# The experts' down projection: its last 64 rows split into rounded parts and remainders, stacked, and multiplied in two one-pass products

**Profiler page.** The page is one execution under the profiler, slowest core; times in us unless marked ns, Lnnn a source line. Parts: engine busy times, 40 slices in busy tenths (PEclk is TensorE's granted clock), DMA queues, the critical chain, the costliest instruction groups (busy, mean ns, idle before and its releaser), DMA issues. The chain is left out here.

```text
span 2073.3 us, 29249 instructions
## 1 busy us (share of the span) xinstructions
PE 1954.0 (94%) x9274; PEld 1433.1 (69%) x9274; DVE 1210.4 (58%) x2691; ACT 867.4 (42%) x2163; POOL 1003.2 (48%) x928
## 2 busy tenths in 40 slices
PE   7989999998999999999987999989969999999996
PEld 6857999876688744666755899977745555555553
DVE  5578887567551022677767888678763343444444
ACT  3555655243412100344435555435425444454451
POOL 1248884212352100577777788385204444554552
PEclk9999999999999999999999999999989999999999
DMA  5552331200311100122133233110336999888886
GB/s 187 200 193 65 99 111 53 83 2 1 122 51 46 36 0 0 43 93 93 60 140 106 76 111 111 58 64 1 122 140 203 315 293 318 216 213 214 218 211 184
DMA packets 104948, 251.47 MB, mean 121 GB/s; under 512 B 14800, under 2 KB 40912, under 8 KB 96304
## 3 DMA queue, kind: packets, MB, share of 16 engines
q1 hardware_dynamic: 82224, 196.02, 27.8%
q0 software_dynamic: 21136, 51.11, 11.7%
q10 hardware_dynamic: 1440, 2.49, 0.3%
HBM read 279.44 MB, written 55.07 MB: 161 GB/s over the span
## 5 line engine op out<-in xcount | busy, mean ns | idle before, releaser
L99 PE MATMUL banks<-L1f_w,L1f_xT 128*128 x760 | 264.4, 492 | 1.9 <-issue 1.0
L2966 POOL DMA_INDIRECT moe_sums<-L1f_y,L1f_row x94 | 149.3, 1588 | 218.7 <-DVE L1f_is_who L2833 162.0
L99 PEld LDWEIGHTS banks<-L1f_w,L1f_xT 128*128 128x128 f32 x760 | 138.1, 192 | 81.5 <-issue 6.6
L160 POOL TENSOR_TENSOR rstd<-rstd,power 128x1 f32<-128x1 f32 x48 | 31.9, 665 | 221.2 <-DVE rstd L154 221.2
L2784 DVE SCALAR_TENSOR_TENSOR L1f_z<-banks,L1f_share,L1f_sg 128x192 f32<-128x192 f32 x95 | 39.7, 418 | 147.8 <-ACT L1f_sg L2717 147.7
L2974 POOL DMA_INDIRECT L1f_xg<-moe_rows,L1f_row x95 | 94.2, 991 | 60.2 <-DVE L1f_spare L2824 24.3
L2717 ACT ACTIVATE L1f_sg<-banks 128x192 f32<-128x192 f32 x95 | 31.4, 331 | 206.2 <-PE banks L99 206.2
L99 PE MATMUL banks<-L0f_down,L0f_z 128*128 128x512 f32 x256 | 111.1, 593 | 1.5 <-DVE L0f_z L2241 1.5
L99 PE MATMUL banks<-L0f_hT_hi,L0f_ug_hi 128*128 128x512 f32 x256 | 100.1, 391 | 0.0
L99 PE MATMUL banks<-L0f_hT_lo,L0f_ug_hi 128*128 128x512 f32 x256 | 99.7, 389 | 0.0
L99 PE MATMUL banks<-L0f_hT_hi,L0f_ug_lo 128*128 128x512 f32 x256 | 99.7, 389 | 0.0
(11 more groups left out here) (433 smaller groups left out, 5730.4 us busy)
## 6 DMA issues: line engine op xcount, KB each, us to landing
L1f_w<-in_experts SPq DMA_DIRECT2D x95, 1280.0 KB
L1f_laid<-moe_counts SPq DMA_DIRECT2D x59, 512.0 KB, 5.3
w<-in_L1x_heads SPq DMA_DIRECT2D x16, 704.0 KB, 4.0
L0x_q<-L0x_far SPq DMA_DIRECT2D x20, 512.0 KB
L1x_q<-L1x_far SPq DMA_DIRECT2D x20, 512.0 KB
w<-in_L0x_heads SPq DMA_DIRECT2D x8, 1216.0 KB, 6.6
L0x_far<-L0x_away_far SPq DMA_DIRECT2D x8, 1024.0 KB
w<-in_wug SPq DMA_DIRECT2D x8, 1024.0 KB, 4.9
```

What stands on the lines that cost most here:

```text
L99: ins = pe.e.matmul(out, w, m, start=first and n == 0, stop=last and n == len(pairs) - 1)
L160: pool.e.tensor_tensor(self.rstd[:, i:i + 1], self.rstd[:, i:i + 1], self.power[:, 0:1], ALU.pow).then_inc(self.rstd_set.sem, 1)
L2966: pool.e.indirect_dma_start(self.sums[j % 2][:, :], bass.IndirectOffsetOnAxis(ap=self.row[:, j:j + 1], axis=0), self.y[j % self.NY][:], No ...
```

**Old kernel.**

- median of 3: 2078.78 us (2078.09 to 2081.0)
- profiled execution, its own time: 2075.09 us
- its span: 2073.3 us
- granted TensorE clock over the span: 0.982
- PE, PEld, DVE, ACT, POOL busy over the span: 94, 69, 58, 42, 48%
- the 95 blocks, first to last down product: 1571 to 2054 us
- chain that ended last, 1930 us to the end: PE to 2031 us, then POOL and DMA of the sums

**Task.**

```python
logits = x @ gate_weight.T                     # 1024 tokens, 32 experts
topv, topi = jax.lax.top_k(softmax(logits), 8)
...                                            # threshold, renormalise
combine = zeros.at[arange(T)[:, None], topi].add(routing_weights)
def expert_step(acc, xs):
    w_gu, w_d, c_e = xs                        # (384, 512), (512, 192)
    g, u = split(x @ w_gu.T, 2)                # 192 each
    return acc + (silu(g) * u) @ w_d.T * c_e[:, None], None
x = x + scan(expert_step, ...)
```

**Patch.** The 64 last rows of the down weights are laid in DRAM twice (rows 0 to 63 and again 64 to 127). ScalarE writes a rounded copy `hi` of all 128 rows, VectorE the remainder `lo` = weights - `hi`. The turned z of those columns is stored stacked: rows 0 to 63 rounded (ScalarE), rows 64 to 127 its remainder (VectorE). Two `fp32r` products, stack with `hi` and stack with `lo`, take the place of the padded float32 product. TensorE reads the slot number of the next block after turning its rows; ScalarE and VectorE each read one too. VectorE writes the remainder of z ahead of its copy of y. The parts lie in `tri_r` and `member`, which are free by then.

```diff
+    def rest_parts(self, j):
+        both = self.member[:].rearrange("p i n -> p (i n)") if j % 2 else self.tri_r[:]
+        return both[:, 0:D], both[:, D:2 * D]
 # tensor
+        last, slot = None, self.slot(pe, 0)
         for j in range(self.BLOCKS + 1):
+            coming = None
             if j < self.BLOCKS:
-                last, slot = slot, pe.e.value_load(self.slot_i[0:1, j:j + 1], min_val=0, max_val=self.NW - 1)
                 self.hidden(pe, j, slot)
             if j + 1 < self.BLOCKS:
                 self.turn_rows(pe, j + 1)
+                coming = self.slot(pe, j + 1)
...
+            last, slot = slot, coming
 # turn_hidden
-        pe.wait_ge(self.zT_set, 2 * j)
+        pe.wait_ge(self.rest_lo, 2 * j)
 # down
-        pe.wait_ge(self.zT_set, 2 * j + 2)
+        pe.wait_ge(self.rest_lo, 2 * j + 2)
         pe.wait_ge(self.y_set, j - 1)
-        pe.e.matmul(out, zT[:, 0, :], self.weights(slot, self.GU, at), start=True, stop=False)
-        pe.e.matmul(out, zT[:, 1, :], self.weights(slot, at, at + D), start=False, stop=True).then_inc(self.y_made.sem, 1)
+        out, rest = self.y_bank(j), self.z_rest[j % 2][:]
+        pe.e.matmul(out, self.zT[j % 2][:], self.weights(slot, self.GU, self.GU + D), start=True, stop=False)
+        accumulate(pe, out, [(rest, part) for part in self.rest_parts(j)], first=False).then_inc(self.y_made.sem, 1)
 # scalar, in the loop over blocks
+            self.rest_high(act, j)
             act.wait_ge(self.hidden_made, j + 1)
...
-            act.e.copy(self.zT[j % 2][:, 0, :], self.z_bank()[:, 0:P]).then_inc(self.zT_set.sem, 1)
-            act.e.copy(self.zT[j % 2][0:E2, 1, :], self.z_bank()[0:E2, P:2 * P]).then_inc(self.zT_set.sem, 1)
+            act.e.copy(self.zT[j % 2][:], self.z_bank()[:, 0:P]).then_inc(self.zT_set.sem, 1)
+            act.e.copy(self.z_rest[j % 2][0:E2, :], self.z_bank()[0:E2, P:2 * P]).then_inc(self.zT_set.sem, 1)
+    def rest_high(self, act, j):
+        slot = self.slot(act, j)
+        act.wait_ge(self.w_in[j % self.NW], 16 * (j // self.NW + 1))
+        act.wait_ge(self.y_made, j - 1)
+        at = self.GU + D
+        act.e.copy(self.rest_parts(j)[0], self.weights(slot, at, at + D)).then_inc(self.w_rest_hi.sem, 1)
 # vector, in the loop over blocks, behind z
+                self.rest_low(dve, j)
             if j + self.AHEAD < self.BLOCKS:
                 self.find_row(dve, j + self.AHEAD)
+            if j < self.BLOCKS:
+                self.z_rest_low(dve, j)
             if 0 < j < self.BLOCKS:      # copy of y of block j - 1
...
+    def rest_low(self, dve, j):
+        hi, lo = self.rest_parts(j)
+        slot = self.slot(dve, j)
+        dve.wait_ge(self.w_rest_hi, j + 1)
+        at = self.GU + D
+        dve.e.tensor_tensor(lo, self.weights(slot, at, at + D), hi, ALU.subtract).then_inc(self.rest_lo.sem, 1)
+    def z_rest_low(self, dve, j):
+        rest = self.z_rest[j % 2]
+        dve.wait_ge(self.zT_set, 2 * j + 2)
+        dve.e.tensor_tensor(rest[E2:P, :], self.z_bank()[0:E2, P:2 * P], rest[0:E2, :],
+                            ALU.subtract).then_inc(self.rest_lo.sem, 1)
 # layout
-        experts[e, 0:E2, at + D:] = dn[e, P:EI, :]
+        experts[e, 0:E2, at + D:] = experts[e, E2:, at + D:] = dn[e, P:EI, :]
```

More of the change, by code:

```diff
@@ L2382, in __init__ @@
         self.sg, self.z = ([sb(f"{key}{i}", [P, EI]) for i in range(2)] for key in ("sg", "z"))
-        self.zT = [sb(f"zT{i}", [P, 2, P]) for i in range(2)]
+        self.zT, self.z_rest = [sb(f"zT{i}", [P, P]) for i in range(2)], [sb(f"z_rest{i}", [P, P], F32R) for i in range(2)]
         self.y = [sb(f"y{i}", [P, D]) for i in range(self.NY)]
@@ L2405, in __init__ @@
         self.lane_set, self.steps_to = take("ffn_scaled", 1), {}
-        self.rest_clear, self.early_clear = take("down_mixed", 2), take("hx_hi", 2)
+        self.w_rest_hi, self.rest_lo = take("wn_set", n), take("copied", 2 * n)
+        self.early_clear = take("hx_hi", 2)
         self.even_back = [take(f"x_landed{i}", 16) for i in range(NT)]
@@ L2584, in tensor @@
         pe.wait_ge(self.planned, 3)
-        slot, last = None, None
+        last, slot = None, self.slot(pe, 0)
         for j in range(self.BLOCKS + 1):
+            coming = None
             if j < self.BLOCKS:
-                last, slot = slot, pe.e.value_load(self.slot_i[0:1, j:j + 1], min_val=0, max_val=self.NW - 1)
                 self.hidden(pe, j, slot)
-            else:
-                last = slot
             if j + 1 < self.BLOCKS:
                 self.turn_rows(pe, j + 1)
+                coming = self.slot(pe, j + 1)
             if j + self.AHEAD < self.LAID:
@@ L2599, in tensor, with slot @@
                 self.turn_hidden(pe, j)
+            last, slot = slot, coming
         self.spread_last(pe)
+    def slot(self, eng, j):
+        return eng.e.value_load(self.slot_i[0:1, j:j + 1], min_val=0, max_val=self.NW - 1)
     def spread_last(self, pe):
@@ L2689, in down @@
     def down(self, pe, j, slot):
-        pe.wait_ge(self.rest_clear, 2)
-        pe.wait_ge(self.zT_set, 2 * j + 2)
+        pe.wait_ge(self.rest_lo, 2 * j + 2)
         pe.wait_ge(self.y_set, j - 1)
-        zT, out, at = self.zT[j % 2], self.y_bank(j), self.GU + D
-        pe.e.matmul(out, zT[:, 0, :], self.weights(slot, self.GU, at), start=True, stop=False)
-        pe.e.matmul(out, zT[:, 1, :], self.weights(slot, at, at + D), start=False, stop=True).then_inc(self.y_made.sem, 1)
+        out, rest = self.y_bank(j), self.z_rest[j % 2][:]
+        pe.e.matmul(out, self.zT[j % 2][:], self.weights(slot, self.GU, self.GU + D), start=True, stop=False)
+        accumulate(pe, out, [(rest, part) for part in self.rest_parts(j)], first=False).then_inc(self.y_made.sem, 1)
     def scalar(self, act):
@@ L2712, in scalar @@
         self.keep_rows(act, 0)
+        act.wait_ge(self.planned, 3)
         act.e.copy(self.tri[0:NE, :], self.upto[0:NE, :]).then_inc(self.counts_set.sem, 1)
         for j in range(self.BLOCKS):
+            self.rest_high(act, j)
             act.wait_ge(self.hidden_made, j + 1)
@@ L2723, in scalar @@
             act.wait_ge(self.y_made, j - 1)
-            act.wait_ge(self.rest_clear, 2)
-            act.e.copy(self.zT[j % 2][:, 0, :], self.z_bank()[:, 0:P]).then_inc(self.zT_set.sem, 1)
-            act.e.copy(self.zT[j % 2][0:E2, 1, :], self.z_bank()[0:E2, P:2 * P]).then_inc(self.zT_set.sem, 1)
+            act.e.copy(self.zT[j % 2][:], self.z_bank()[:, 0:P]).then_inc(self.zT_set.sem, 1)
+            act.e.copy(self.z_rest[j % 2][0:E2, :], self.z_bank()[0:E2, P:2 * P]).then_inc(self.zT_set.sem, 1)
         act.wait_ge(self.y_made, self.BLOCKS)
@@ L2951, in gpsimd @@
         self.begin(pool)
-        for zT in self.zT:
-            pool.e.memset(zT[:, 1, :], 0.0).then_inc(self.rest_clear.sem, 1)
         pool.wait_ge(self.h_kept, 16 * (NT + 1))
```

**Forecast.** The prediction took TensorE as setting the pace of the 95 blocks; from 2078.8 us, about 31 us off and about 1 us given back at the end made 2049 us, range 2038 to 2066.

**Outcome.** New time over old: 0.9834, so faster.

| | before | changed |
|---|---|---|
| median, runs taken together | 2079.42 us (4 runs, 2078.09 to 2081.0) | 2042.07 us (4 runs, 2040.04 to 2048.24) |
| ratio, 95% interval | | 0.9834 (0.9814 to 0.9854) |
| span of the profiled execution | 2073.3 us | 2041.6 us |
| first to last down product (loop) | 480.7 us | 447.6 us |
| period of the early, of the late blocks | 5.42, 4.96 us | 5.02, 4.57 us |

The period is the distance between the starts of one block's first down product and the next block's; early are the first 29 periods, in which TensorE also computes the counts of block j + 5.

The account below looks back on a forecast made before the run.

Parts of the forecast that it names:

- The bound: In the 95 blocks: TensorE sets the pace, busy for all of 100.00 us between 1600 and 1700 us.
- The saving per block: In TensorE's down product: 0.86 - 0.55 = 0.31 us saved per block, 29 us over 95, perhaps a little more.
- Work added to ScalarE and VectorE: In each block: added copy, subtractions and register reads stay hidden, eating most of VectorE's 1.31 us before z.
- The tail: At the kernel's end: the last sums leave later because y's copy comes later, giving back about 1 us.
- DMA: In the early blocks: DMA, at a share of 0.98, may hold some back, widening the range upward.
- The rival: In the blocks: TensorE's register read empties its queue or VectorE's chain overruns, 2096 us; chance of slower 0.09.

**Why the prediction was right in direction and range, and where its size was off.**

The prediction forecast 2049 us: 31 us off the block loop and 1 given back at its end. The main cause of the measured 37 us between the medians (2079.42 to 2042.07 us; by the ratio 34.5, in the two traces 31.7) is TensorE's time in the down product of the 95 blocks. One float32 product of 512 columns, 0.86 us, gave way to two one-pass products of 0.46 us together, and TensorE sets the pace of nearly every block, so the block's period fell from 5.42 to 5.02 us in the early blocks and from 4.96 to 4.57 in the late ones. With the float32 product put back and all the added work of the other engines kept, the kernel took 2077.85 us, 0.9997 of before (0.9985 to 1.0009): the gain was gone.

**The bound.** The prediction took TensorE as the engine that sets the pace, from its 100.00 busy us in 100. That held: without the second one-pass product the undisturbed periods fell by 0.23 and 0.24 us, all that it costs.

**The saving per block, the step that was mis-sized.** The prediction put it at 0.31 us, with 0.28 us for a one-pass product taken from the pair that computes the counts for a later block, and 29 us in all, "perhaps a little more", because the new pair shares one stationary operand. It was 0.39 us, or 35.7 us over the 92 full periods: a one-pass product costs 0.23 us here. The pair used as the measure costs no more; its start was misread. The prediction took 0.55 us for it, from the recorded start of its first product to the next product. But that start (line 2659) is recorded 0.03 us after that of the last transpose of rows (line 2669) ahead of it:

```profile
1700.92 0.27 PE L2669 MATMUL banks<-ident,L1f_xg 128*128 128x128 f32 x1
1700.95 0.48 PE L2659 MATMUL banks<-L1f_upto,L1f_owner_r 128*128 128x512 f32 x1
```

In a late block, where the float32 product follows the same transpose, it starts 0.11 us after it:

```profile
1954.27 0.27 PE L2669 MATMUL banks<-ident,L1f_xg 128*128 128x128 f32 x1
1954.38 0.59 PE L2694 MATMUL banks<-L1f_w,L1f_zT 128*128 x1
```

From the transpose on, the pair adds 1701.50 - 1700.92 - 0.11 = 0.47 us, and the periods say the same: an early block, which has the pair, takes 5.42 us and a late one, without it, 4.96 us, so the pair costs 0.46 us, 0.23 per product, as much as the new one. The shared operand is not what made the difference. The 16 one-pass products at the end of the kernel before, in 3.58 us from the first start to the last, have 0.23 us between starts as well, but for the first gap of 0.31. The Trainium skill, "VectorE: DVE Perf Modes", in the section on the trn2 errata for SBUF sources, gives 215 ns for a matmul of 512 columns; the 0.23 to 0.24 us of these runs lie a little above it.

**Work added to ScalarE and VectorE stays hidden.** The prediction said that it eats most of VectorE's 1.31 us of idle time ahead of z, but not all. 0.51 us were left, and of the 0.68 us between z and its transpose's weight load 0.50. With the float32 product back the late blocks are at 4.96 us as before, so this work costs nothing while TensorE has a period that long. At 4.57 us it costs nothing either: without the second one-pass product, and with this work kept, the late period still fell to 4.33 us. The subtraction of 512 columns measured 0.69 us; the Trainium skill, "VectorE: DVE Perf Modes", in the same section, gives 691 ns for a float32 `tensor_tensor` add of that size, and the trace agrees.

**The tail.** The prediction gave back 1 us at the end, because y's copy comes later. From the last down product to the end it was 0.9 us more, 22.1 against 21.2. The traces fit that reason: the last copy of y begins 0.11 us ahead of the last down product (2019.43 and 2019.54 us), where before it was 0.78 us ahead (2051.37 and 2052.15). No run tests it by itself, and one trace of each kernel is little for a difference of 0.9 us.

**DMA.** The prediction let DMA "hold some back" only in the range. It did take 4.8 us, and not where the share of the early blocks was read: the changed kernel keeps its 5.02 us there. The loss is at 1727 us. The late blocks get their counts by DMA, and these transfers begin (at 1712.8 us) while the expert weights still load. ScalarE waits 11.3 us for them in three waits, stores z late, and the down product waits 3.6 us; after these pauses the granted clock reads 0.77 and 0.80 in windows of 4 us, where it is 1.00 in the windows of 4 us before and behind. Together the stretch is 6.7 us over the median period. With the transfers begun four blocks later these 6.7 us were gone, at the price of four more products for counts (1.8 us). In the kernel before, the stretch was 1.9 us over: the shorter block made a small wait into a large one.

**The rival.** The prediction's way to a slower time was that TensorE's register read in its new place would empty the queue, or that VectorE's chain would go round too slowly. Neither happened. The read was the other way about: with the read back in its old place the changed kernel took 2050.98 us, ratio 0.9873 (0.9856 to 0.9890), about 8 us more (4.3 us in the trace's loop), and moving the read alone in the kernel before gave 0.9984 (0.9973 to 0.9994), 3.3 us. The prediction counted nothing for the read, because before TensorE showed next to no idle time at it; it missed that the shorter block cuts the window in which the read hides. The kernel with the float32 product put back has the early read too and stood at 0.9997, so the added work may take back a part of the 3.3 us; the intervals overlap, the loops of the two traces are 478.8 and 478.1 us, and that stays open. Copying y ahead of the remainder of z gave 0.9849 (0.9830 to 0.9867), no difference that can be told from the changed kernel.

So three parts of the loop's -33.2 us are to be kept apart: -35.7 us from the product, +4.8 us at the start of the counts' transfers, and -2.3 us in the other late periods and the last two. Most of these 2.3 us are before's odd periods of 5.1 to 5.2 us, which the early read alone removed. The forecast of 2049 us, 7 us from the measured median, owes something to luck: 6.7 us too little for the product and nothing for the 4.8 us of the transfers partly cancel.

**What to carry to other kernels.**

A float32 product whose stationary side uses half of the rows can be had for 0.46 us instead of 0.86 by stacking rounded part and remainder, if the other engines have the idle time in the block to make the parts; here VectorE's idle time ahead of z fell by 0.8 us. Price a product by what a block with it takes longer than a block without it. Start to start is safe among products of one kind; where a one-pass product follows another kind, its recorded start came 0.08 us early behind a transpose and 0.40 us early behind half a float32 product. When the pacing engine's block becomes shorter, look again at whatever hid in it, register reads and transfers that begin while DMA is full, since a wait that was nearly hidden comes back larger. Here the read was worth 4.3 us in the trace and about 8 us between medians, and the transfers 4.8 us.

**What the runs showed of the hardware that was not expected.**

- A register read on TensorE cost nothing that its idle time showed, and still 0.05 us in most late blocks when it stood ahead of eight matmuls with register addresses: from their first start to the next transposes they took 2.63 us instead of 2.58, in the longer blocks up to 2.68 (1937.55 - 1934.87), with almost no idle time reported. All of it lies between the first of the eight and the second, 0.37 to 0.42 us instead of 0.32. Only the period shows it.
- A one-pass product is recorded as starting 0.03 us after the matmul of another kind ahead of it, though that one takes 0.11 us (a transpose) or 0.43 us (half a float32 product). Its own cost, 0.23 us, shows only in the distance over the whole.
- Copying on ScalarE from a register address had up to 1.28 us of "issue" before it in the late blocks, whose periods all the same stayed at 4.57 us.
- DMA shares above 1 (1.05 at 388 GB/s) go with landings of the laid counts of up to 17.5 us, where their median over the run is 6.3 us.
